# Mask row loaded ahead of the first half of x, one weight cast moved behind the outputs, and the last attention steps and the second modulation split between engines

## The chip, the cores and the metric

One Trainium2 chip, all 8 of its cores, each with the same program on two of the 16 batches (two dies, cores 0 to 3 and 4 to 7). The metric is the device time of one execution in microseconds (us), that of the slowest core; runs are compared by their median. Engines: PE (TensorE, matmuls), PEld (its weight loads), DVE (VectorE), ACT (ScalarE), POOL (GpSimd), SP (SyncE, which here issues almost all DMAs).

## The reference, cut to what matters

```python
x = x + L0(x, cond, Wq, Wo)          # x: (16, 128, 256); cond: 0/1 mask (16, 256)
x = x + L1(x, cond, ada_w, ada_b, qkv_w, qkv_b, out_w, out_b, ffn_w1, ffn_b1, ffn_w2, ffn_b2)

def L0(x, mask, Wq, Wo):             # 8 heads of 16, the same q as query, key and value
    qh = heads(transpose(x) @ Wq.T)
    logits = (0.25 * qh @ qh^T * mask_k + (1 - mask_k) * -1e30) * mask_q
    return transpose((softmax(logits) @ qh) @ Wo.T)

def L1(x, t, ...):                   # 16 heads of 128
    shift1, scale1, gate1, shift2, scale2, gate2 = split(t @ ada_w + ada_b, 6)
    x1 = ln(x) * (1 + scale1) + shift1
    q, k, v = split(x1 @ qkv_w + qkv_b)
    x = x + gate1 * ((softmax(q @ k^T / sqrt(128)) @ v) @ out_w + out_b)
    x2 = ln(x) * (1 + scale2) + shift2
    return x + gate2 * (gelu(x2 @ ffn_w1 + ffn_b1) @ ffn_w2 + ffn_b2)
```

All in fp32.

## The kernel before, in words

Each engine has a program of its own, written out in order by hand; engines meet through semaphores (`pe_y`, `dve_ol`, ...) and nothing reorders the work. The sources of the order are the five blocks `sync`, `gpsimd`, `tensor`, `scalar` and `vector` in `build`.

**Loads.** SP issues in this order: first half of `X` (L317), the mask row `mrow` (L318, 2 KB), second half of `X` (L319), `adaw`, `sml`, weight units 0 to 2, `row`, unit 3, and later units 4 to 9, each when its slot of `raw` is free (L315). ACT issues one load, the constants `fst` (L799).

**Start.** DVE copies the mask row into `mrow_r` (L998); PE spreads it over the partitions with a matmul against ones (L532), runs `WARMED` = 2 small matmuls whose result nobody reads (L534), and then `stack(0)` and `stack(1)` (L410), the first products with `X`, which wait for the first half of `X`. DVE makes the keys and queries from them (L929, L1011), and PE makes the scores (`scores`, L424) whose maxima DVE takes (L935). Four groups of four heads go through this, two for each batch.

**Weights.** A product in full precision is made of three: high by high, low by high, high by low (`products`, L289). The high part of a weight piece (128 x 512) is a cast by ACT or DVE (`high`, L786 and L917), the low part is raw minus high on POOL (`low`, L339). A unit has four pieces: queries, keys, values, and the rows of `out_w` for its two heads; the casts of even pieces from unit 3 on are ACT's, those of odd pieces DVE's.

**Attention in L1.** Eight steps j = 0 to 7; step j holds four (head, batch) pairs (`parts`): two heads of one unit in batch 0 and two of an earlier unit in batch 1; step 6 holds unit 7 in batch 0 and unit 5 in batch 1, and step 7 holds units 6 and 7 in batch 1. Per step PE makes scores (`attend`, L628), DVE their maxima (`largest`, L1071), ACT the exponentials (`exponents`, L855), DVE divides by the sums (`normal_probs`, L1076, L1079), PE transposes (`turn_probs`, L638), DVE copies the transposed ones to SBUF (`turned`, L1089), PE multiplies by V (`weigh_values`, L648), ACT takes the high part of the outcome (`outputs` of ACT, L864), DVE its low part (`outputs` of DVE, L1084, into `o_lo`), and PE multiplies both by `out_w` (`result`, again L289), summing all steps in `Yb[0]` and `Yb[1]`. In the last step the low part is made in another way: PE subtracts the high part inside its PSUM bank (L732) and ACT copies the remainder (L887).

**After attention.** DVE forms the new x and its layer norm for one batch (`add_attention`, `normalise_start`, `normalise_end`; L1128 to L1205), PE transposes it (`turn_rows`, L516), ACT scales and shifts it (`modulate`, L793, two instructions of 128 x 128 for a batch), and PE begins the hidden layer (`hidden`, L746), then the layer back (`project_back`).

Of the kernel before, what the change touches and what calls it, by code (L numbers as in the profile page):

```python
# [22 lines left out]
ALU = mybir.AluOpType  # L23
# [34 lines left out]
GUESS = float(0x5f3759df - 2 ** 22 - 2 ** 30)  # L58
WARMED = 2

# [51 lines left out]
def build(nc, x, cond, first, small, rows, ada_w, weights, out):  # L112
# [8 lines left out]
    with top:  # L121
# [79 lines left out]
        def out_bank(j):  # L201
# [22 lines left out]
            "act_o", "pe_oT", "dve_rin", "dve_ctx", "pe_ctxT", "act_ctxT", "dve_ctxT", "pe_out", "dve_x"))  # L224
        pool_cond, pe_rest, act_ol = sem("pool_cond"), sem("pe_rest"), sem("act_ol")
        pe_ada, act_ada, pe_adaT, dve_ada, dve_qb, pe_gate, dve_gate, pool_r1, pool_r2, pool_yg = (sem(n) for n in (
# [73 lines left out]
        with nc.Block() as block:  # L300

            @block.sync
            def _(sp):
                def unit(i):
# [10 lines left out]
                    sp.dma_start(dst, weights[i]).then_inc(l_raw[i % RAW_SLOTS], 16)  # L315

                sp.dma_start(X[:, 0, :], x[:, 0, :]).then_inc(l_x[0], 16)  # L317
                sp.dma_start(mrow[:, :], cond.rearrange("b d -> (b d)").partition_broadcast(1)).then_inc(l_row, 16)  # L318
                sp.dma_start(X[:, 1, :], x[:, 1, :]).then_inc(l_x[1], 16)  # L319
# [14 lines left out]
            def _(pool):  # L334
# [41 lines left out]
                for i in range(EARLY, SPLIT_UNITS):  # L376
                    for p in range(i * PIECES, (i + 1) * PIECES):
                        low(p)
                    if i - EARLY in range(NB):
                        residual(i - EARLY)  # L380
# [22 lines left out]
            def _(pe):  # L403
# [97 lines left out]
                def spread_gates():  # L501
# [8 lines left out]
                    last.then_inc(pe_gate, 1)  # L510

                def turn_rows(use, b):

                    pe.wait_ge(dve_xn, NB * use + b + 1)
                    for k in range(KT):
                        last = nc.tensor.transpose(Nb[use][b][:, k * P:(k + 1) * P], xn[:, b, k * P:(k + 1) * P], ident)  # L516
                    last.then_inc(pe_xn, 1)
# [135 lines left out]
                def result(j, which=range(4)):  # L653

                    pe.wait_ge(*((act_ol, 1) if j == STEPS - 1 else (dve_ol, j + 1)))
                    for i in which:
                        (u, b), hh = parts(j)[i // UH], i % UH
                        pe.wait_ge(pool_lo, low_done(PIECES * u + 3))
                        c0 = 3 * PIECE + hh * DIM
                        first_one = hh == 0 and u == 0  # L660
                        last_one = hh == UH - 1 and u == UNITS - 1
                        last = products(Yb[b][:, 0:DIM], lambda k: o_hi[:, j % 2, i * T:(i + 1) * T],
                                        lambda k: o_lo[:, j % 2, i * T:(i + 1) * T], weight(high_of, u, c0, DIM),
                                        weight(low_of, u, c0, DIM), first_one, last_one, range(1))
                        if last_one:
                            last.then_inc(pe_yb, 1)
                    if j < STEPS - 2 and i == 3:
                        last.then_inc(pe_y, 1)
# [22 lines left out]
                for j in range(STEPS - 2):  # L691
# [19 lines left out]
                    else:  # L711
# [21 lines left out]
                                 skip_group_check=True).then_inc(pe_rest, 1)  # L733
                result(j, ahead)
                turn_rows(1, 0)
                result(j, behind)

# [25 lines left out]

                raw_landed(pe, W1_UNIT)
                for b in range(NB):
                    pe.wait_ge(act_m, NB + b + 1)
# [10 lines left out]
            def _(act):  # L777
# [10 lines left out]
                def modulate(use, b, shift, scale):  # L788

                    act.wait_ge(dve_ada, 5 if use else 2)  # L790
                    act.wait_ge(pe_xn, NB * use + b + 1)
                    for k in range(KT):
                        last = nc.scalar.activation(mod[:, k, b * T:(b + 1) * T], Nb[use][b][:, k * P:(k + 1) * P],  # L793
                                                    ACT.Identity, bias=ada[:, shift + k, b:b + 1],
                                                    scale=ada[:, scale + k, b:b + 1])
# [112 lines left out]
            def _(dve):  # L908
# [171 lines left out]

                def outputs(j):

                    dve.wait_ge(act_oh, j + 1)
                    dve.tensor_tensor(o_lo[:, j % 2, :], out_bank(j)[:, :], o_hi[:, j % 2, :].bitcast(F32),  # L1084
                                      ALU.subtract).then_inc(dve_ol, 1)
# [18 lines left out]
                for j in range(1, STEPS - 2):  # L1104
                    largest(j)
                    high(2)
                    normal_probs(j)
                    values((j + 1,), None)
                    outputs(j - 1)
                    keys((j + 2,), None)  # L1110
                    turned(j)
                j = STEPS - 1
                last_values(0)
                largest(j - 1)
                normal_probs(j - 1)
                largest(j)
                outputs(j - 2)
                turned(j - 1)
                last_values(1)
                normal_probs(j)  # L1120
# [27 lines left out]
                normalise_start(dve, ln[0], x2[:, 0, :], 1, dve_x2, 1)  # L1148
                normalise_end(dve, ln[0], x2[:, 0, :], xn[:, 0, :], 1).then_inc(dve_xn, 1)
                add_attention(1)  # L1150
                normalise_start(dve, ln[1], x2[:, 1, :], 1, dve_x2, 2)
# [112 lines left out]
```

## Time and profile before

| | us |
|---|---|
| median of 3 runs (lowest to highest) | 119.9 (119.86 to 120.13) |
| the profiled execution's own time | 119.38 |
| its span, slowest of 8 cores | 117.6 |
| spans of the 8 cores | 116.5 to 117.6 |

| engine | busy us | share of the span | instructions |
|---|---|---|---|
| PE | 109.5 | 93% | 905 |
| PEld | 96.8 | 82% | 905 |
| DVE | 83.8 | 71% | 177 |
| ACT | 58.0 | 49% | 167 |
| POOL | 54.6 | 46% | 57 |

The span runs from the first to the last instruction of a core; the execution's own time is 1.8 us longer. Start times in the profile count from the start of the span. The chain of waits (the work that ended last, followed back) lies on PE for 70% of the span, DVE 13%, DMA 7%, ACT 5%.

### The profile page before, as it was taken

The page shows a single profiled execution, that of the slowest core. Times are in us where ns is not written, and L with a number is a line of the kernel's source. Part 1 is how long each engine was busy: PE and PEld are TensorE (multiplying, and loading weights), DVE is VectorE, ACT ScalarE, POOL GpSimd, SP SyncE. Part 2 cuts the span into 40 slices and gives each one's busy share as a digit, 9 for nine tenths or more (in the row PEclk, how much of TensorE's full clock was granted, in tenths as well). Part 3 has the DMA queues.
Part 4 walks back from the last instruction along what each step waited for, and adds up shares of the span by engine and source line. Part 5 has one row for each costly group of instructions (what it writes and reads, how often), then busy time and mean ns, then how long its engine had stood idle before and what let it go on. Part 6 is the DMA issues. An engine that isn't in the chain of part 4 may idle for free.

```text
span 117.6 us, 2396 instructions; the slowest of 8 cores (116.5 to 117.6 us)
## 1 busy us (share of the span) xinstructions
PE 109.5 (93%) x905; PEld 96.8 (82%) x905; DVE 83.8 (71%) x177; ACT 58.0 (49%) x167; POOL 54.6 (46%) x57
## 2 busy tenths in 40 slices
PE   7799999999999999988999999999999897899980
PEld 3566565665899999968999999999998885899980
DVE  2258748686786998895995976949867776673671
ACT  4303558664732945660760663626625652582710
POOL 3000466000009597999949559288195001079200
PEclk9999999999999999999999999999999999999999
DMA  3799999971000059999681190000000000000002
GB/s 94 155 341 319 335 321 355 421 275 61 3 0 3 0 123 335 276 268 276 184 293 42 25 309 28 0 0 0 0 6 0 0 0 0 6 6 3 0 2 87
DMA packets 2734, 14.54 MB, mean 124 GB/s; under 512 B 289, under 2 KB 1057, under 8 KB 1314
## 3 DMA queue, kind: packets, MB, share of 16 engines
q1 hardware_dynamic: 2578, 14.25, 38.3%
q8 instruction: 7, 0.11, 0.4%
q10 hardware_dynamic: 144, 0.14, 0.3%
q14 instruction: 5, 0.04, 0.1%
HBM read 14.12 MB, written 0.26 MB: 122 GB/s over the span
## 4 chain that ended last, share of the span: by engine, by line
PE 70%; DVE 13%; DMA 7%; ACT 5%; issue 1%; POOL 1%; SPq 0%; ACTq 0%
PE bank L289 29%; PE bank L746 6%; DMA raw<-in_weights 5%; PE bank L424 5%; PE bank L628 5%; PE bank L648 5%; PE bank L451 3%; PE bank L586 3%; DVE mx L935 3%; PE bank L436 3%; ACT V L855 2%; PE bank L410 2%; DMA mrow<-in_cond 2%; DVE V L1079 2%; DVE nm L1071 2%; DVE q_hi L1084 2%
## 5 line engine op out<-in xcount | busy, mean ns | idle before, releaser
L339 POOL TENSOR_TENSOR w_lo<-raw,w_hi 128x512 fp32r<-128x512 f32 x21 | 26.3, 1280 | 26.3 <-DVE xn L1205 15.6
L855 ACT ACTIVATE V<-bank,nm 128x128 f32<-128x128 f32 x32 | 11.3, 366 | 20.7 <-DVE nm L1071 20.7
L289 PE MATMUL bank<-last_hi,q_hi 128*128 128x256 f32 x64 | 12.8, 296 | 1.9 <-DVE q_hi L1084 1.2
L289 PE MATMUL bank<-mod_hi,w_hi 128*128 128x256 f32 x48 | 13.9, 290 | 0.0
L289 PE MATMUL bank<-mod_hi,w_lo 128*128 128x256 f32 x48 | 13.5, 281 | 0.0
L289 PE MATMUL bank<-mod_lo,w_hi 128*128 128x256 f32 x48 | 13.5, 280 | 0.0
L935 DVE TENSOR_REDUCE mx<-bank 128x2 fp32r<-128x512 f32 x16 | 10.0, 684 | 4.4 <-PE bank L424 4.4
L339 POOL TENSOR_TENSOR last_lo<-raw,last_hi 128x512 fp32r<-128x512 f32 x9 | 12.4, 1381 | 1.4 <-ACT last_hi L786 1.4
L811 ACT ACTIVATE pt<-bank 128x512 f32<-128x512 f32 x16 | 8.5, 597 | 9.0 <-PE bank L436 8.9
L289 PEld LDWEIGHTS bank<-last_hi,q_hi 128*128 128x128 f32 x64 | 9.7, 189 | 2.9 <-DVE q_hi L1084 2.0
L848 ACT ACTIVATE Q<-bank,qb_s 128x256 f32<-128x256 f32 (+1 forms) x20 | 7.4, 436 | 6.6 <-PE bank L289 5.2
L1071 DVE TENSOR_REDUCE nm<-bank 128x4 f32<-128x512 f32 x8 | 5.5, 690 | 7.1 <-PE bank L628 7.0
L289 PE MATMUL bank<-w_hi,mod_hi 128*128 128x256 f32 x32 | 9.9, 309 | 0.0
L289 PEld LDWEIGHTS bank<-mod_hi,w_lo 128*128 128x128 f32 x48 | 9.1, 189 | 0.0
L289 PEld LDWEIGHTS bank<-mod_hi,w_hi 128*128 128x128 f32 x48 | 9.0, 189 | 0.0
L289 PEld LDWEIGHTS bank<-mod_lo,w_hi 128*128 128x128 f32 x48 | 9.0, 188 | 0.0
L289 PE MATMUL bank<-last_lo,q_hi 128*128 128x256 f32 x32 | 9.0, 280 | 0.0
L289 PE MATMUL bank<-w_hi,mod_lo 128*128 128x256 f32 x32 | 8.9, 280 | 0.0
L289 PE MATMUL bank<-w_lo,mod_hi 128*128 128x256 f32 x32 | 8.9, 279 | 0.0
L786 ACT CAST w_hi<-raw 128x512 fp32r<-128x512 f32 x15 | 8.5, 623 | 0.0
L628 PE MATMUL bank<-K,Q 128*128 128x128 f32 x64 | 8.4, 274 | 0.0
L648 PE MATMUL bank<-mask,V 128*128 128x128 f32 x64 | 8.4, 274 | 0.0
(136 smaller groups left out, 276.2 us busy)
## 6 DMA issues: line engine op xcount, KB each, us to landing
raw<-in_weights SPq DMA_DIRECT2D x10, 1024.0 KB, 9.2
adaw<-in_ada_w SPq DMA_DIRECT2D x1, 1536.0 KB, 8.9
row<-in_rows SPq DMA_DIRECT2D x1, 1536.0 KB, 21.9
X<-in_x SPq DMA_DIRECT2D x2, 128.0 KB, 2.9
out<-ctxT SPq DMA_DIRECT2D x2, 128.0 KB, 1.9
fst<-in_first ACTq DMA_DIRECT2D x1, 132.0 KB, 2.7
sml<-in_small SPq DMA_DIRECT2D x1, 90.0 KB, 8.8
mrow<-in_cond SPq DMA_DIRECT2D x1, 2.0 KB
```

Source lines behind the costliest of these rows:

```text
L289: last = nc.tensor.matmul(bank, l(k), r(k), start=(start and i == 0), stop=(stop and i == len(terms) - 1))
L339: pool.tensor_tensor(low_of(unit, c0, PIECE), raw_piece(p), high_of(unit, c0, PIECE).bitcast(F32), ALU.subtract).then_inc(pool_lo, 1)
L424: last = nc.tensor.matmul(ring[(4 * n + h) % RING0][:, kt * DIM:(kt + 1) * DIM], k_rows[r, n, kt * P:(kt + 1) * P], q_rows[r, n, 0:DIM], s ...
L628: last = nc.tensor.matmul(score_bank(j)[:, i * T:(i + 1) * T], Q[:, u % KEPT, i % UH, b, :], K[:, u % KEPT, i % UH, b, :], start=True, sto ...
L648: last = nc.tensor.matmul(out_bank(j)[:, i * T:(i + 1) * T], V[:, u % KEPT, b, i % UH * DH:(i % UH + 1) * DH], pT[:, i, :], start=(i == 0 ...
L746: last = nc.tensor.matmul(Hb[n % len(Hb)][:, c % 2 * T:(c % 2 + 1) * T], raw_of(W1_UNIT, k * MLP + c * P, P), mod[:, k, one[b]], start=(k ...
L786: nc.scalar.copy(high_of(unit, c0, PIECE), raw_piece(p)).then_inc(act_hi, 1)
L811: nc.scalar.activation(pt[:, n % 2, h // 2, h % 2, :], ring[i % RING0][:, :], ACT.Exp, scale=DK ** -0.5).then_inc(act_exp, 1)
L848: last = nc.scalar.activation(dst, Qb[:, i * n:(i + 1) * n], ACT.Identity, bias=qb_s[:, h:h + 1], scale=SC)
L855: last = nc.scalar.activation(probs[:, j % 2, i, :], score_bank(j)[:, i * T:(i + 1) * T], ACT.Exp, bias=nm[:, j % 2, i:i + 1], accum_out=s ...
L935: dve.tensor_reduce(mx[:, i % RING0, :], ring[i % RING0][:, :].rearrange("p (k q) -> p k q", k=2), AX_X, ALU.max, negate=True).then_inc(dv ...
L1071: dve.tensor_reduce(nm[:, j % 2, :], score_bank(j)[:, :].rearrange("p (i k) -> p i k", k=T), AX_X, ALU.max, negate=True).then_inc(dve_mx, 1)
```

## The change

1. SP issues the mask row first and the first half of `X` second; `WARMED` goes from 2 to 1.
2. In step j = 1 DVE casts only one piece ahead of the probabilities, and the other (piece 19, the `out_w` rows of unit 4) after `outputs(0)`.
3. In the last steps DVE's `outputs(5)` is cut in two halves of 256 columns, the first (unit 6 in batch 0) ahead of `largest(7)`, the second after `turned(6)`; PE's two halves of `result(5)` wait for one half each. `result(6)` waits for a count that is higher by one because of that.
4. POOL holds the low part of its last piece (35, of `ffn_w2`) until DVE has divided the last probabilities (`dve_p` = 8).
5. In the last step PE makes the products with the high part of the outcome, eight matmuls, ahead of the wait for ACT's low part, then the four with the low part, and only then `turn_rows(1, 0)`; before, all twelve waited for ACT and stood half ahead of and half behind `turn_rows(1, 0)`.
6. The second modulation of batch 0 is divided: ACT makes its first half, DVE its second (a new `tensor_scalar`), from two PSUM banks; the hidden layer waits for both (`dve_mod`).

```diff
-WARMED = 2
+WARMED = 1
...
+                sp.dma_start(mrow[:, :], cond.rearrange("b d -> (b d)").partition_broadcast(1)).then_inc(l_row, 16)
                 sp.dma_start(X[:, 0, :], x[:, 0, :]).then_inc(l_x[0], 16)
-                sp.dma_start(mrow[:, :], cond.rearrange("b d -> (b d)").partition_broadcast(1)).then_inc(l_row, 16)
...
                     for p in range(i * PIECES, (i + 1) * PIECES):
+                        if p == SPLIT_UNITS * PIECES - 1:
+                            pool.wait_ge(dve_p, STEPS)
                         low(p)
...
+                def last_result(term, which=range(4)):
+
+                    for i in which:
+                        (u, b), hh = parts(STEPS - 1)[i // UH], i % UH
+                        pe.wait_ge(pool_lo, low_done(PIECES * u + 3))
+                        o, of = ((o_hi, high_of), (o_hi, low_of), (o_lo, high_of))[term]
+                        last = nc.tensor.matmul(Yb[b][:, 0:DIM], o[:, (STEPS - 1) % 2, i * T:(i + 1) * T],
+                                                of(u, 3 * PIECE + hh * DIM, DIM), start=False, stop=term == 2 and i == 3)
+                    return last
+
                 def turn_rows(use, b):
 
                     pe.wait_ge(dve_xn, NB * use + b + 1)
                     for k in range(KT):
-                        last = nc.tensor.transpose(Nb[use][b][:, k * P:(k + 1) * P], xn[:, b, k * P:(k + 1) * P], ident)
+                        bank = Tb if (use, k) == (1, 1) else Nb[use][b]
+                        last = nc.tensor.transpose(bank[:, k * P:(k + 1) * P], xn[:, b, k * P:(k + 1) * P], ident)
...
-                    pe.wait_ge(*((act_ol, 1) if j == STEPS - 1 else (dve_ol, j + 1)))
+                    halves = j == STEPS - 3 and which[0] or j == STEPS - 2
+                    pe.wait_ge(dve_ol, j + 2 if halves else j + 1)
...
-                        last_one = hh == UH - 1 and u == UNITS - 1
+                        last_one = hh == UH - 1 and (u, b) == (UNITS - 1, 0)
...
-                result(j, ahead)
+                for i in range(4):
+                    last_result(0, (i,))
+                    last_result(1, (i,))
+                pe.wait_ge(act_ol, 1)
+                last_result(2).then_inc(pe_yb, 1)
                 turn_rows(1, 0)
-                result(j, behind)
...
                 raw_landed(pe, W1_UNIT)
+                pe.wait_ge(dve_mod, 1)
...
-                    for k in range(KT):
+                    for k in range(1 if (use, b) == (1, 0) else KT):
                         last = nc.scalar.activation(mod[:, k, b * T:(b + 1) * T], Nb[use][b][:, k * P:(k + 1) * P],
...
-                def outputs(j):
+                def outputs(j, cols=slice(0, 4 * T)):
 
                     dve.wait_ge(act_oh, j + 1)
-                    dve.tensor_tensor(o_lo[:, j % 2, :], out_bank(j)[:, :], o_hi[:, j % 2, :].bitcast(F32),
+                    dve.tensor_tensor(o_lo[:, j % 2, cols], out_bank(j)[:, cols], o_hi[:, j % 2, cols].bitcast(F32),
                                       ALU.subtract).then_inc(dve_ol, 1)
...
                     largest(j)
-                    high(2)
+                    high(1 if j == 1 else 2)
                     normal_probs(j)
                     values((j + 1,), None)
                     outputs(j - 1)
+                    if j == 1:
+                        high(1)
                     keys((j + 2,), None)
                     turned(j)
                 j = STEPS - 1
                 last_values(0)
                 largest(j - 1)
                 normal_probs(j - 1)
+                outputs(j - 2, slice(0, 2 * T))
                 largest(j)
-                outputs(j - 2)
                 turned(j - 1)
+                outputs(j - 2, slice(2 * T, 4 * T))
                 last_values(1)
...
                 normalise_end(dve, ln[0], x2[:, 0, :], xn[:, 0, :], 1).then_inc(dve_xn, 1)
+                dve.wait_ge(dve_ada, 5)
+                dve.wait_ge(pe_xn, NB + 1)
+                dve.tensor_scalar(mod[:, 1, 0:T], Tb[:, P:2 * P], ada[:, SCALE2 + 1, 0:1], ada[:, SHIFT2 + 1, 0:1],
+                                  ALU.mult, ALU.add).then_inc(dve_mod, 1)
                 add_attention(1)
```

The order of work at three places. Line numbers are those of each kernel's own file; the new one's are higher by up to 21.

DVE in step j = 1, from `largest(1)` to `keys` of unit 3 (`w_hi` and `last_hi` are the casts of pieces 17 and 19, `V<-V,rinv` the probabilities, `q_hi<-bank,q_hi` the outputs). Before:

```order
L1071 TENSOR_REDUCE nm<-bank 128x4
L917 CAST w_hi<-raw 128x512
L917 CAST last_hi<-raw 128x512
L1076 RECIPROCAL rinv<-sums 128x4
L1079 TENSOR_TENSOR V<-V,rinv 128x512
L1067 TENSOR_TENSOR V<-bank,row 128x512
L1084 TENSOR_TENSOR q_hi<-bank,q_hi 128x512
L1047 TENSOR_TENSOR K<-bank,sml 128x512
```

Now:

```order
L1089 TENSOR_REDUCE nm<-bank 128x4
L935 CAST w_hi<-raw 128x512
L1094 RECIPROCAL rinv<-sums 128x4
L1097 TENSOR_TENSOR V<-V,rinv 128x512
L1085 TENSOR_TENSOR V<-bank,row 128x512
L1102 TENSOR_TENSOR q_hi<-bank,q_hi 128x512
L935 CAST last_hi<-raw 128x512
L1065 TENSOR_TENSOR K<-bank,sml 128x512
```

The second cast moved from ahead of the reciprocal to behind the outputs, and stands ahead of the keys of unit 3.

DVE from `normal_probs(6)` to `outputs(6)` (`nm` are the maxima of step 7, `mask<-bank` is `turned(6)`, `V<-bank,row` is `last_values(1)`). Before:

```order
L1079 TENSOR_TENSOR V<-V,rinv 128x512
L1071 TENSOR_REDUCE nm<-bank 128x4
L1084 TENSOR_TENSOR q_hi<-bank,q_hi 128x512
L1089 COPY mask<-bank 128x512
L1053 TENSOR_TENSOR V<-bank,row 128x256
L1076 RECIPROCAL rinv<-sums 128x4
```

Now:

```order
L1097 TENSOR_TENSOR V<-V,rinv 128x512
L1102 TENSOR_TENSOR q_hi<-bank,q_hi 128x256
L1089 TENSOR_REDUCE nm<-bank 128x4
L1107 COPY mask<-bank 128x512
L1102 TENSOR_TENSOR q_hi<-bank,q_hi 128x256
L1071 TENSOR_TENSOR V<-bank,row 128x256
L1094 RECIPROCAL rinv<-sums 128x4
```

The outputs became two of half the width, one ahead of the maxima and one behind the copy.

PE from the subtraction in the last step to the hidden layer (`last_hi`, `last_lo` are the rows of `out_w`, `q_hi` holds the outcome's high and low part, L516 and L529 are `turn_rows(1, 0)`). Before:

```order
L732 MATMUL bank<-q_hi,minus_r 128x512
L289 MATMUL bank<-last_hi,q_hi 128x256 x2
L289 MATMUL bank<-last_lo,q_hi 128x256
L289 MATMUL bank<-last_hi,q_hi 128x256 x2
L289 MATMUL bank<-last_lo,q_hi 128x256
L516 MATMUL bank<-fst,xn 128x128 x2
L289 MATMUL bank<-last_hi,q_hi 128x256 x2
L289 MATMUL bank<-last_lo,q_hi 128x256
L289 MATMUL bank<-last_hi,q_hi 128x256 x2
L289 MATMUL bank<-last_lo,q_hi 128x256
L746 MATMUL bank<-xm,raw 128x128 x16
```

Now:

```order
L746 MATMUL bank<-q_hi,minus_r 128x512
L520 MATMUL bank<-last_hi,q_hi 128x256
L520 MATMUL bank<-last_lo,q_hi 128x256
...
L520 MATMUL bank<-last_hi,q_hi 128x256 x4
L529 MATMUL bank<-fst,xn 128x128 x2
L763 MATMUL bank<-xm,raw 128x128 x16
```

The twelve products stand together ahead of the transposes, those with the low part last; the line "..." stands for three more pairs like the one above it.

## Rows read from the trace of the kernel before

**Rows 1.** Windows: busy time (x instructions) of PE, PEld, DVE, ACT, POOL; granted clock; DMA.
```profile
54.00:86.00 32.00, 32.00 (x279) 32.00 (x278) 24.85 (x38) 15.87 (x52) 22.06 (x19) 1.00 0.30 98
```

**Rows 2.** Chain of waits at the start, core 2: start us, length us, what.
```profile
0.74 0.38 SPq L317
...
1.17 2.26 DMA mrow<-in_cond
...
4.72 0.32 PE bank L534 x2
5.04 1.81 PE bank L410 x4
...
7.28 2.07 PE bank L424 x16
```

**Rows 3.** View by source line, L317 and L319: issue to landing of X's halves.
```profile
DMA to landing us min/median/max: 2.5/2.5/2.5
...
DMA to landing us min/median/max: 3.2/3.2/3.2
```

**Rows 4.** Chain of waits of core 7, the first scores.
```profile
7.37 1.12 PE bank L424 x16
```

**Rows 5.** Chain of waits, step j = 1, core 2.
```profile
49.47 1.44 DVE last_hi L917
...
51.03 1.02 DVE V L1079
...
52.65 0.61 DVE q_hi L1084
```

**Rows 6.** Timeline, step j = 1: start, length, engine, line, what, [idle before <-releaser].
```profile
49.15 1.48 POOL L339 TENSOR_TENSOR last_lo<-raw,last_hi 128x512 fp32r<-128x512 f32 x1
...
51.64 1.00 POOL L350 TENSOR_TENSOR oT<-oT,X 128x256 f32<-128x256 f32 x1
...
52.10 0.66 PE L638 MATMUL bank<-fst,V 128*128 128x128 f32 x4 [0.30 <-DVE V L1079]
...
53.30 0.50 PE L289 MATMUL bank<-last_hi,q_hi 128*128 128x256 f32 x2 [0.54 <-DVE q_hi L1084]
```

**Rows 7.** View by source line, L917 and L1079: ns min/median/max, first and last start.
```profile
L917 DVE CAST last_hi<-raw x6: 412/1493/1515, 44.8 to 80.8; 128x512 fp32r<-128x512 f32 x6
...
L1079 DVE TENSOR_TENSOR V<-V,rinv x8: 691/856/1695, 40.5 to 92.6; 128x512 f32<-128x512 f32 x8
```

**Rows 8.** Timeline, steps 6 and 7.
```profile
88.41 1.27 POOL L339 TENSOR_TENSOR last_lo<-raw,last_hi 128x512 fp32r<-128x512 f32 x1
...
89.20 1.02 DVE L1079 TENSOR_TENSOR V<-V,rinv 128x512 f32<-128x512 f32 x1
...
90.43 0.60 PE L638 MATMUL bank<-fst,V 128*128 128x128 f32 x4
...
91.35 0.68 DVE L1089 COPY mask<-bank 128x512 f32<-128x512 f32 x1
...
91.48 0.50 PE L289 MATMUL bank<-last_hi,q_hi 128*128 128x256 f32 x2 [0.45 <-DVE q_hi L1084]
...
91.95 0.41 DVE L1053 TENSOR_TENSOR V<-bank,row 128x256 f32<-128x256 f32 x1
...
92.30 1.05 PE L648 MATMUL bank<-mask,V 128*128 128x128 f32 x8
```

**Rows 9.** Chain of waits, from the last low part to the hidden layer.
```profile
97.83 0.59 ACT q_hi L887
...
99.91 0.82 ACT xm L793 x2
```

**Rows 10.** Timeline of DVE, the norm of batch 0 and the start of batch 1.
```profile
98.91 0.41 DVE L1205 TENSOR_SCALAR xn<-ctx,ln_mean_var,ln_rstd 128x256 f32<-128x256 f32 x1
...
100.63 0.42 DVE L1128 TENSOR_TENSOR ctxT<-bank,gate 128x256 f32<-128x256 f32 x1 [1.30 <-PE bank L289]
```

**Rows 11.** View by source line, L793: ns min/median/max.
```profile
L793 ACT ACTIVATE xm<-bank,ada x8: 449/454/458, 29.6 to 106.8; 128x128 f32<-128x128 f32 x8
```

More of the change, by code:

```diff
@@ L224, in build @@
             "act_o", "pe_oT", "dve_rin", "dve_ctx", "pe_ctxT", "act_ctxT", "dve_ctxT", "pe_out", "dve_x"))
-        pool_cond, pe_rest, act_ol = sem("pool_cond"), sem("pe_rest"), sem("act_ol")
+        pool_cond, pe_rest, act_ol, dve_mod = sem("pool_cond"), sem("pe_rest"), sem("act_ol"), sem("dve_mod")
         pe_ada, act_ada, pe_adaT, dve_ada, dve_qb, pe_gate, dve_gate, pool_r1, pool_r2, pool_yg = (sem(n) for n in (
```

## The prediction

> **What bounds the kernel now.** I read the chain of waits first, then the timeline where the chain leaves PE, then single lines for durations. The chain begins with SP's issue of X's first half, goes on with the landing of the mask row, and then through PE [rows 2]: the mask row, second in SP's queue, opens the program, and what follows it at the start moves with it. In the middle the chain leaves PE once, in step j = 1, through two casts, the probabilities and the outputs on DVE [rows 5]; PE stands idle twice there, 0.30 us before `turn_probs(1)` and 0.54 before `result(0)` [rows 6]. From 54 to 86 us PE is busy for 32.00 of 32.00 us [rows 1]: nothing on another engine matters there, but whatever reaches PE earlier is passed on whole. After 86 us the chain goes back and forth between DVE, PE and ACT [rows 8, 9], and each step of it counts. So the change touches three places that set the end (start, step 1, last steps), and PE joins them rigidly.
>
> **The start.** With the mask row first, its load is issued at 0.74 and not at 1.17 [rows 2]: 0.43 us. Of the two warming matmuls one goes, half of 0.32 [rows 2]: 0.16. `stack(0)` could then start 0.59 earlier, at 4.45 and not at 5.04 [rows 2]. It now also waits for X's first half, issued second, at about 1.17; the two halves land 2.5 and 3.2 us after issue [rows 3], so at 3.7 to 4.4: just in time. Nothing else in SP's queue changes its place, since the second half stays third. I take **0.5**: 0.59 less a margin for a late landing on the slowest core. The ends: 0.1, if X lands at 4.9, and 0.6. From there on this stretch is a chain of PE and DVE, and the next weight load is issued on a signal from POOL that moves with it.
>
> The removed matmul could cost something. The sixteen products of the first scores take 2.07 us on core 2 and 1.12 on core 7 [rows 2, 4], the same work at about half and at full pace: the lower level of TensorE's clock (1.2 GHz) and the upper (2.4 GHz). The slowest core already does all of them at the lower level, so a later rise costs nothing there; it would cost 0.95 in every later round of scores that it still covers. I charge nothing and make a rival of it. The Trainium skill (TensorE: Matmul & The Clock Gate, What's actually happening) says that the lower clock is the default and that activity releases it; by that rule, taking work away speaks against this edit. No run here shows yet whether one small matmul matters, since both paces occur with two.
>
> **Step j = 1.** The moved cast takes 1.44 on the chain [rows 5]; its wait does not vanish but is replaced. `normal_probs(1)` now comes right behind the first cast, which ends near 49.5 [rows 5], but POOL works on a low part until 49.15 + 1.48 = 50.63 [rows 6]. How such a meeting ends is seen in step 6: the POOL piece ends at 88.41 + 1.27 = 89.68, and the probabilities, started at 89.20, end at 90.22, 0.54 later [rows 8]; alone they take 0.69 [rows 7]. So here they end at 50.63 + 0.54 = 51.17, not at 51.03 + 1.02 = 52.05 [rows 5]: 0.88 earlier. Values and outputs follow in the same steps; the outputs end at 52.65 + 0.61 - 0.88 = 52.38 [rows 5]. PE has its probabilities before it wants them (it was ready 0.30 before 52.10 [rows 6]), and `result(0)` starts 0.88 earlier, near 52.4 and not at 53.30 [rows 6]. The moved cast, from 52.4 on, meets POOL's two residual instructions, the last of which (1.00 long now [rows 6]) should end near 52.6; it ends about 0.3 behind that, the keys of unit 3 take 0.61 like other copies of that width [rows 5], so they are there at 53.5, and `attend(2)` is due when the twelve products of `result(0)` are through, at 53.8. I take **0.88**. POOL wants the moved piece only after three other low parts of 1.27 each [rows 8]; its use is two steps away. The ends: 1.05, if PE goes from `turn_probs(1)` to `result(0)` without a stop, and 0.1, if the cast meets a whole low part (rival 1).
>
> The Trainium skill (SBUF — State Buffer, Who interferes with whom) says that DVE's casts, and its instructions with two SBUF inputs, share a port pair with GpSimd as an exclusive lock: the second to start waits for the first to end. The trace agrees: a cast takes 0.41 at its shortest and 1.49 at the median [rows 7]. By bandwidth sharing alone the moved cast would be slow anywhere; by the lock it depends on which POOL instruction it meets, which is what rival 1 turns on.
>
> **The last steps.** POOL's piece 35 is held, so the probabilities of step 6 lose their meeting with it: the next DVE instruction starts about 0.33 earlier (1.02 less 0.69 [rows 7, 8]). That time pays for the first half of the outputs: half as wide, near 0.41 as another copy of 256 columns [rows 8], started before the previous one has drained. So `largest(7)` starts when it did, and ACT's exponentials with it. `result(5)` no longer waits for DVE (0.45 idle, start at 91.48 [rows 8]) but follows `turn_probs(6)`. DVE's `turned(6)` is next: `turn_probs(6)` ends at 90.43 + 0.60 = 91.03 [rows 8], so it runs from 91.06 to 91.74, not from 91.35 to 92.03 [rows 8], and `weigh_values(6)`, which stood at 92.30 behind `result(5)` [rows 8], starts at 91.88: **0.42**. Behind it the same instructions follow in the same order (high part, low part, `result(6)`, norm of batch 0), and DVE has the second half of the outputs, `last_values(1)` and the probabilities of step 7 done before it is wanted, so the 0.42 reaches xn. That low part of piece 35 runs later, beside DVE work that reads PSUM; PE wants it only in the layer back, behind the whole hidden layer. If that cover were gone it would cost its 1.27 [rows 8].
>
> Making the eight high products ahead of ACT's low part hides ACT's 0.59 [rows 9], but I cost it at nothing: before, xn was ready only at 98.91 + 0.41 = 99.32 [rows 10], and `turn_rows(1, 0)` had to wait for that in any case. The cover is the norm on DVE; once PE is ahead, xn alone is late.
>
> The divided modulation: two ACT instructions take 0.82 [rows 9], one takes 0.45 [rows 11], so **0.37** goes. DVE's half is an operation that the trace of before lacks; it is half as wide as the 0.41 of `xn` [rows 10], so at most 0.41 and below ACT's. It delays batch 1's norm by no more than that, and that norm is free earlier, since it now waits less for PE (1.30 idle before 100.63 [rows 10]). From the hidden layer on PE has its work in the same order as before. Last steps: 0.42 + 0.37 = 0.79, with ends of 0.4 (only one of the two) and 1.2 (all of the 0.45 idle and some restarts too).
>
> **Sum.** 0.5 + 0.88 + 0.79 = 2.17 us off the profiled execution's 119.38 (span 117.6): 117.2. The median of the runs shown is 119.9, 0.52 above that execution, so I forecast 119.9 - 2.17 = **117.7**.
>
> **Rivals.**
> 1. The moved cast meets a whole low part of POOL. Then it ends some 1.27 + 0.3 behind 52.4, the keys come near 54.5, and `attend(2)` waits 0.7; of the 0.88 some 0.15 is left. Sum 1.44, time 118.5. For it: the low parts of unit 4 follow the residuals at once in POOL's program, and the median cast is a long one [rows 7]. Against: POOL's two residual instructions stand just there. Chance 0.2. The lock that the Trainium skill states (SBUF — State Buffer, Who interferes with whom) would produce just this.
> 2. X's first half lands late because the mask row and the constants go ahead: the start gives 0.1, sum 1.8, time 118.1. For it: 3.2 us was seen for the half issued third [rows 3]. Against: the mask row is 2 KB. Chance 0.12.
> 3. Slower: TensorE's clock rises later because less work stands before the first scores. Each further round of scores at the lower pace costs 0.95 (2.07 less 1.12 [rows 2, 4]); three more rounds follow, 2.85 in all, so the change comes out slower only from the third on: 119.9 - 2.17 + 2.85 = 120.6. Against: one core of those shown reaches the upper level before its first scores with nearly the same work. Chance 0.04.
> 4. The edits do what they say, but another wait takes their place in the last steps (DVE's new order makes `result(6)` late) and a late cast adds to it: about 119.7. Chance 0.04, most of it still no slower.
>
> The forecast's own case keeps 0.6.
>
> **How the numbers follow.** Own case 117.2 to 118.2; with rivals 1 and 2 the range reaches 118.8, and downward, with the upper ends (0.6, 1.05, 1.2: sum 2.85), 117.0. So 117.0 to 118.8 for 8 in 10. About 0.2% is what a measurement of this kernel can tell from no change. Faster by more than that: own case, rivals 1 and 2 and a little of 4, 0.93; the same 0.03; slower 0.04.
>
> **What would show it.** Right: the first score products start half a us earlier; no idle of 0.5 on PE ahead of `result(0)`; `attend(2)` not waiting for the keys; the probabilities of step 6 at 0.69; `weigh_values(6)` right behind `turned(6)`; one ACT instruction between `turn_rows(1, 0)` and the hidden layer. Wrong: a PE wait for X, for K of unit 3, or a second round of scores at 2 us; any of these names its rival. A batch-1 norm that comes late for `turn_rows(1, 1)` would break the last step.

## The result and the profile after

The changed kernel takes **116.38 us** (median of 4 runs, 116.36 to 117.67) against 119.94 for the kernel before (4 runs, 119.86 to 120.13): ratio 0.973, 95% interval 0.966 to 0.980. Ratios, and the median core used further down, are of the fast executions alone, while a median time counts all of them, also those in which a die or a core ran some per cent longer. The forecast was 117.7, with a range from 117.0 to 118.8. The direction was right; the gain was 3.6 us, not 2.2, and the time fell below the range. The profiled executions stand at 119.38 and 116.38, their spans at 117.6 (slowest core 2) and 114.6 (slowest core 7); the eight spans now run from 113.6 to 114.6.

One core followed through both traces (core 2, us from the start of its span) tells which stretch gave what:

| mark | before | after | difference | forecast so far |
|---|---|---|---|---|
| first maxima of the scores | 9.37 | 7.35 | -2.02 | -0.5 |
| `result(0)` starts | 53.30 | 50.40 | -2.90 | -1.38 |
| `attend(3)` starts | 62.86 | 60.33 | -2.53 | -1.38 |
| sums of step 6 (reciprocal) | 88.99 | 86.46 | -2.53 | -1.38 |
| `xn` of batch 0 | 98.91 | 95.99 | -2.92 | -1.80 |
| hidden layer starts | 100.86 | 97.60 | -3.26 | -2.17 |
| span | 117.6 | 114.1 | -3.5 | -2.17 |

`attend(3)` is taken from the chain of waits, the other starts from the timeline. The last 0.24 lies behind DVE's last instruction, in the store of the result: from the start of that instruction to the end of the span core 2 takes 2.79 before and 2.55 after, and the eight cores 2.52 to 2.79 and 2.53 to 2.63.

**The start.** The timeline of the changed kernel, core 2:

```profile
0.74 0.34 SPq L317 DMA_DIRECT2D mrow<-in_cond  x1
...
2.10 0.42 DVE L1016 CAST mrow_r<-mrow 1x512 fp32r<-1x512 f32 x1 [0.56 <-DMA mrow<-in_cond]
...
2.90 0.78 PE L545 MATMUL bank<-mrow_r,one_r 128*128 128x512 f32 x1
...
3.81 1.95 PE L412 MATMUL bank<-X,wq_pad 128*128 128x256 f32 x4
...
6.13 1.15 PE L426 MATMUL bank<-Q,K 32*128 32x256 f32 x16 [0.15 <-DVE K L1029]
...
7.35 2.48 DVE L953 TENSOR_REDUCE mx<-bank 128x2 fp32r<-128x512 f32 x4 [0.42 <-PE bank L426]
```

DVE takes the row 1.36 us after its issue (0.74 to 2.10); second in the queue it took 2.26 to landing [rows 2]. PE goes from the constant matmuls into the row's matmul without a stop. Before, it stood idle there, as the timeline of the kernel before shows for the same core, and made the scores at half the pace:

```profile
3.92 0.80 PE L532 MATMUL bank<-mrow_r,one_r 128*128 128x512 f32 x1 [0.68 <-DVE mrow_r L998]
...
7.21 2.09 PE L424 MATMUL bank<-Q,K 32*128 32x256 f32 x16
```

The row's matmul starts 1.02 earlier, the scores 1.08 earlier (7.21 to 6.13), and they take 0.94 less (2.09 to 1.15): together the 2.02 of the table. On cores 0 to 7 the first scores took 1.24, 2.09, 2.09, 1.73, 2.09, 2.09, 1.34 and 1.15 before on the timeline (the chain of waits has 2.07 for core 2 and 1.12 for core 7 [rows 2, 4]); they take 1.15 on every core after.

**Step j = 1.** Timeline of the changed kernel, core 2; it answers to [rows 6]:

```profile
47.13 1.47 POOL L339 TENSOR_TENSOR last_lo<-raw,last_hi 128x512 fp32r<-128x512 f32 x1
...
47.85 1.29 DVE L1097 TENSOR_TENSOR V<-V,rinv 128x512 f32<-128x512 f32 x1
...
50.27 0.63 DVE L935 CAST last_hi<-raw 128x512 fp32r<-128x512 f32 x1
...
50.40 0.50 PE L289 MATMUL bank<-last_hi,q_hi 128*128 128x256 f32 x2 [0.19 <-DVE q_hi L1102]
50.58 3.96 POOL L339 TENSOR_TENSOR w_lo<-raw,w_hi 128x512 fp32r<-128x512 f32 x3
```

The probabilities wait for POOL's low part and end at 49.14, 0.54 behind its end at 48.60: the meeting that the forecast took from step 6. PE's two waits of 0.30 and 0.54 [rows 6] are one of 0.19, and the moved cast takes 0.63. From the first maxima to `result(0)` it is 43.05 instead of 43.93: the forecast 0.88.

**What step 2 takes back.** The chain of waits, core 2, first the kernel before:

```profile
54.98 0.89 PE bank L628 x8
...
61.45 1.41 PE bank L289 x12
62.86 0.89 PE bank L628 x8
```

The same stretch of the chain after the change:

```profile
52.08 0.91 PE bank L641 x8
...
53.61 1.20 DVE w_hi L935
...
58.65 1.68 PE bank L289 x12
60.33 0.89 PE bank L641 x8
```

Before, PE alone carried the chain here. Now it leaves PE in step 2 as it had in step 1. The timeline shows DVE's two casts, its low part of the outcome and the start of `result(1)`, before:

```profile
56.52 1.37 DVE L917 CAST w_hi<-raw 128x512 fp32r<-128x512 f32 x1
...
57.81 0.95 DVE L917 CAST last_hi<-raw 128x512 fp32r<-128x512 f32 x1
...
60.43 0.67 DVE L1084 TENSOR_TENSOR q_hi<-bank,q_hi 128x512 fp32r<-128x512 f32 x1
...
61.20 0.48 PE L289 MATMUL bank<-last_hi,q_hi 128*128 128x256 f32 x2
```

After:

```profile
54.49 1.48 POOL L339 TENSOR_TENSOR last_lo<-raw,last_hi 128x512 fp32r<-128x512 f32 x1
...
54.74 1.52 DVE L935 CAST last_hi<-raw 128x512 fp32r<-128x512 f32 x1
...
57.92 0.68 DVE L1102 TENSOR_TENSOR q_hi<-bank,q_hi 128x512 fp32r<-128x512 f32 x1
...
58.65 0.51 PE L289 MATMUL bank<-last_hi,q_hi 128*128 128x256 f32 x2
```

DVE's two casts, now from 53.61 to 56.26, run beside POOL's low parts and end 0.40 later than before, counted from `attend(2)` on (its first matmul starts at 54.82 before and at 51.92 after). DVE's low part ends at 58.60, PE has nothing left to do, and `result(1)` starts after a stop of 0.10. From `attend(2)` to `attend(3)` it is 8.25 instead of 7.88: 0.37 of the 0.88 is given back. PE is busy for 31.89 of the 32 us that answer to [rows 1].

**Last steps.** Timeline of DVE after the change, core 2, which answers to [rows 8, 10]:

```profile
86.46 0.18 DVE L1094 RECIPROCAL rinv<-sums 128x4 f32<-128x4 f32 x1 [1.57 <-ACT V L873]
86.67 0.69 DVE L1097 TENSOR_TENSOR V<-V,rinv 128x512 f32<-128x512 f32 x1
87.28 0.41 DVE L1102 TENSOR_TENSOR q_hi<-bank,q_hi 128x256 fp32r<-128x256 f32 x1
...
88.54 0.69 DVE L1107 COPY mask<-bank 128x512 f32<-128x512 f32 x1 [0.25 <-PE bank L651]
...
95.99 0.42 DVE L1230 TENSOR_SCALAR xn<-ctx,ln_mean_var,ln_rstd 128x256 f32<-128x256 f32 x1
```

The probabilities take 0.69, and from the reciprocal to `xn` it is 9.53 instead of 9.92 (0.39). From `xn` to the hidden layer it is 1.61 instead of 1.95 (0.34).

### The profile page after: what moved, and what is told of

Its sections match the earlier page's. It is cut to its first block, busy times and chain, and to the rows that moved or that the text cites. A ratio compares the mean times of both kernels' runs of the same rounds, so it can differ in the third digit from the quotient of the medians.

```text
span 114.6 us, 2396 instructions; the slowest of 8 cores (113.6 to 114.6 us)
## 1 busy us (share of the span) xinstructions
PE 107.5 (94%) x904; PEld 95.8 (84%) x904; DVE 83.3 (73%) x179; ACT 57.7 (50%) x166; POOL 54.7 (48%) x57
## 4 chain that ended last, share of the span: by engine, by line
PE 70%; DVE 13%; DMA 9%; ACT 3%; issue 1%; POOL 1%; SPq 0%; DVEq 0%; ACTq 0%
PE bank L289 30%; DMA raw<-in_weights 7%; PE bank L763 6%; PE bank L641 6%; PE bank L661 5%; PE bank L426 4%; PE bank L453 4%; PE bank L599 3%; DVE mx L953 3%; PE bank L438 3%; DMA X<-in_x 2%; PE bank L651 2%; PE bank L412 2%; PE bank L489 1%; ACT V L873 1%
## 5 line engine op out<-in xcount | busy, mean ns | idle before, releaser
L289 PE MATMUL bank<-last_hi,q_hi 128*128 128x256 f32 x56 | 11.1, 295 | 0.8 <-DVE q_hi L1102 0.8
L289 PEld LDWEIGHTS bank<-last_hi,q_hi 128*128 128x128 f32 x56 | 8.5, 189 | 1.3 <-DVE q_hi L1102 1.3
L763 PE MATMUL bank<-xm,raw 128*128 128x128 f32 x64 | 7.5, 276 | 0.7 <-ACT xm L811 0.7
```

The costliest lines, as they stand in the source:

```text
L289: last = nc.tensor.matmul(bank, l(k), r(k), start=(start and i == 0), stop=(stop and i == len(terms) - 1))
L763: last = nc.tensor.matmul(Hb[n % len(Hb)][:, c % 2 * T:(c % 2 + 1) * T], raw_of(W1_UNIT, k * MLP + c * P, P), mod[:, k, one[b]], start=(k ...
```

## The experiments

Each time stands beside that of the kernel before on the same chip. To read terms of a few tenths I also give the **median core**: the median of the eight spans of a run, over the runs; it is 117.25 to 117.35 for the kernel before on three chips.

### The start

The order of the loads alone (`s1_swap`, the kernel before with one edit):

```diff
+sp.dma_start(mrow[:, :], ...)
 sp.dma_start(X[:, 0, :], x[:, 0, :])
-sp.dma_start(mrow[:, :], ...)
```

> The kernel before with the mask row first in SP's queue, and nothing else (two warming matmuls stay). Theory A: without X ahead of it the row lands 0.6 to 0.7 us sooner, PE goes from its constant matmuls to the mask matmul without the pause of 0.67 us, its clock rises ahead of the first scores on every core, and the first scores take 1.1 to 1.2 us instead of 2.07 on the slow cores; the first maxima start near 7.4 instead of 9.37, time about 117.9. Theory B (the load alone, no effect of the clock): the first scores still take about 2.0 on some cores, gain 0.6 to 0.7, time about 119.2.

118.22 against 120.02, ratio 0.982 (0.978 to 0.987); median core 115.38 (-1.87). By the median core one edit gives more than half of the whole gain (3.2). The timeline of core 7:

```profile
2.13 0.41 DVE L998 CAST mrow_r<-mrow 1x512 fp32r<-1x512 f32 x1 [0.59 <-DMA mrow<-in_cond]
...
2.90 0.77 PE L532 MATMUL bank<-mrow_r,one_r 128*128 128x512 f32 x1
...
3.79 2.02 PE L410 MATMUL bank<-X,wq_pad 128*128 128x256 f32 x4
...
6.06 1.15 PE L424 MATMUL bank<-Q,K 32*128 32x256 f32 x16
```

The row's matmul starts at 2.90 on all eight cores with no stop, and the first scores take 1.15 to 1.37.

One warming matmul instead of two, alone (`s2_warm1`) and with the order of the loads (`s3_start`):

```diff
-WARMED = 2
+WARMED = 1
```

> The kernel before with one warming matmul instead of two, mask row still second. Theory A: the pause ahead of the mask matmul stays (0.67 us), so the first scores stay at about 2.0 us on some cores; only 0.1 us goes, time 119.8. Theory B (one matmul fewer is the gain at the start, as it lets X's products start earlier): 0.5 us or more goes, time 119.4 or below. A third: fewer matmuls make the clock rise later, 120.4 or above.

119.82 against 120.02, ratio 1.000 (0.997 to 1.002), median core 117.20: nothing. The pauses ahead of the row's matmul are still there (0.59 to 1.28).

> The kernel before with the whole start edit: mask row first in the queue and one warming matmul, all else as before. With the mask row first alone it was 118.22 against 120.02. Pause theory: first scores at 1.15 us on every core, median 117.7 to 118.3 against about 119.9, ratio 0.981 to 0.986. Forecast's working (issue 0.43 and 0.16 us of matmul): 119.4, ratio 0.996. If the removed matmul takes its own 0.1 to 0.2 us off the path beyond the swap, the spans fall to 115.2 and below; if it holds the clock down, some core shows first scores above 1.3 us.

117.83 against 120.03, ratio 0.982 (0.978 to 0.985), median core 115.35: what the order of the loads gives alone. First scores 1.15 to 1.57. So the removed matmul neither pays nor costs; in its place PE's weight loads wait 0.23 to 0.41 for `X` on six cores (`stack(0)` starts at 3.58 to 3.79, and at 3.79 to 3.80 in `s1_swap`).

Is it the pause that decides the pace of the scores, or the earlier row? `s4_fill` leaves the loads as before and gives PE one more constant matmul to do while it waits:

```diff
-for n in (2 * DIM, P):
+for n in (2 * DIM, P, 160):
```

> The kernel before with one more matmul on constants of 160 columns, which fills PE's pause ahead of the mask matmul; the loads keep their order, two warming matmuls stay. Theory A (the pause is what holds the clock down): the first scores take 1.1 to 1.2 us on every core, the first maxima start near 8.4 instead of 9.37, time 118.9 to 119.1, though work was only added. Theory B (the clock has no part): time as before or 0.1 above it, 119.9 to 120.1.

119.69 against 120.02, ratio 0.996 (0.992 to 0.999), median core 116.35 (-0.9). The row landed late on some cores in spite of it (its matmul starts at 3.84 to 5.61), so the eight cores show short pauses and long ones. Core 0, then core 3, in the timeline of PE:

```profile
3.98 0.79 PE L532 MATMUL bank<-mrow_r,one_r 128*128 128x512 f32 x1 [0.20 <-DVE mrow_r L998]
4.89 1.15 PE L410 MATMUL bank<-X,wq_pad 128*128 128x256 f32 x4
6.71 1.15 PE L424 MATMUL bank<-Q,K 32*128 32x256 f32 x16 [0.45 <-DVE K L1011]
...
4.13 0.80 PE L532 MATMUL bank<-mrow_r,one_r 128*128 128x512 f32 x1 [0.35 <-DVE mrow_r L998]
5.05 2.02 PE L410 MATMUL bank<-X,wq_pad 128*128 128x256 f32 x4
7.42 2.09 PE L424 MATMUL bank<-Q,K 32*128 32x256 f32 x16
```

The row's matmul is 0.15 apart on the two cores, the end of the scores 1.65 (7.86 and 9.51). With the row no earlier than before, cores 0 and 6 (pauses of 0.20 and none) make the scores in 1.15, and their spans are 116.0 and 116.3; the six with pauses of 0.35 to 1.83 have spans of 117.2 to 118.7. One of these (core 5, pause 0.64) makes the scores in 1.27 all the same, so a pause does not always cost the pace. Without one the pace is never lost whole: the longest first scores of a core whose PE did not pause are 1.57 (`s3_start`, core 2), against 2.09 with a pause. The median core gains 0.9 here, of the 1.87 of `s1_swap`, though most cores still pause: at least about half of what the earlier row is worth is the pace, the rest its earlier start.

The other way round, `h1_hole` takes a constant matmul out of the changed kernel:

```diff
-for n in (2 * DIM, P):
+for n in (2 * DIM,):
```

> The changed kernel without the second constant matmul (128 columns, 0.49 us), so that PE pauses for about 0.4 us ahead of the mask matmul; all else as in the changed kernel. Theory A: the first scores take about 2.0 us again on some cores, 0.8 to 0.9 more, time about 117.3. Theory B: time as the changed kernel's, 116.4, or a little below.

117.56 against 120.02, ratio 0.978 (0.973 to 0.984): 0.8 less than the changed kernel gains (2.46, and 3.30 in `a0_again`, each against the kernel before on its own chip), but not in the expected way. The row's matmul starts at 2.52 to 2.88 without a pause; on four cores the pause moved to `X`. The timeline of PE on core 1, whose span is 115.9, and which is the slowest:

```profile
2.61 0.79 PE L545 MATMUL bank<-mrow_r,one_r 128*128 128x512 f32 x1
4.08 2.08 PE L412 MATMUL bank<-X,wq_pad 128*128 128x256 f32 x4 [0.57 <-DMA X<-in_x]
6.51 2.09 PE L426 MATMUL bank<-Q,K 32*128 32x256 f32 x16
```

Core 3 (pause 0.33) takes 1.84 for the scores, cores 4 and 7 (0.16 and 0.22) take 1.15. Of the four cores without a pause three take 1.15 (core 0 with a span of 113.6) and one 1.52.

### Step j = 1

The changed kernel again as an anchor (`a0_again`, no edit), and with the cast put back (`c1_cast_back`):

```diff
-high(1 if j == 1 else 2)
+high(2)
...
-if j == 1:
-    high(1)
```

> The changed kernel itself, unaltered, as the yardstick of this group. 116.4 to 116.8, ratio to the kernel before 0.970 to 0.975; the first scores at 1.1 to 1.2 us on every core; one core now and then late by its unit-4 weights.

116.36 against 119.66, ratio 0.972 (0.969 to 0.975), median core 114.10. Core 2 waits 0.30 for `X` here and is the slowest (115.0); its first scores take 1.15 all the same, as on the other seven.

> The changed kernel with the moved cast put back ahead of the probabilities of step 1. If the cast's place is worth the forecast 0.88 us: PE idles 0.3 and 0.5 us there again on every core, 117.2. If the landing of unit 4's weights is what bounds this stretch on the slowest core (7.8 us in the profile of the changed kernel), most cores lose 0.9 but the slowest loses little, time 116.5 to 116.8. If the moved cast met POOL's lock and cost as much as it freed: no difference on any core.

116.85, ratio 0.978 (0.972 to 0.983), median core 114.55: the cast's place is worth 0.45 to 0.5. PE's waits of 0.32 and 0.54 in step 1 are back, and from the first maxima to `result(0)` it is 43.92 on core 2 again; in step 2 PE has no wait, as before, and from `attend(2)` to `attend(3)` it is 7.87 again. That is 0.88 gained and 0.37 given back, on the typical core.

### The last steps

Outputs of step 5 in one piece again (`o1_whole`), no hold on POOL (`p1_no_hold`), and neither of the two (`q1_neither`; with the outputs whole, PE's wait for `result(5)` goes back to one count too):

```diff
 o1_whole:
-outputs(j - 2, slice(0, 2 * T))
 largest(j)
+outputs(j - 2)
 turned(j - 1)
-outputs(j - 2, slice(2 * T, 4 * T))
...
 p1_no_hold:
-if p == SPLIT_UNITS * PIECES - 1:
-    pool.wait_ge(dve_p, STEPS)
```

> The changed kernel with outputs(5) whole again, behind the maxima of step 7; POOL's hold stays. If the halving gives the forecast 0.42: about 0.4 more, 116.8, with result(5) waiting for DVE as before. Rival: the hold alone already starts everything on DVE 0.33 earlier, result(5) waits only 0.1 us more and the time moves by 0.0 to 0.1, as turned(6) cannot start before PE's transposes in any case.

> The changed kernel with POOL's hold on its last low piece taken out, all else as changed. Forecast's working: the 0.42 us term came from the outputs of step 5 being halved and paid for by the hold; without the hold the probabilities of step 6 meet POOL's piece again (1.02 us and not 0.69), DVE runs 0.33 us later from there, and the whole goes to about 116.4 + 0.3 = 116.7. Rival H (the hold alone carries the last-steps gain, halving does nothing, as the kernel with whole outputs suggests): the whole 0.42 goes, 116.8. Rival N (neither carries it alone; what freed DVE is only that either one is there): 116.4 to 116.5.

> The changed kernel with the outputs of step 5 whole again and POOL's hold taken out, all else as changed. If the forecast's 0.42 us term exists at all, it is gone here: 116.4 + 0.4 = 116.8, whichever of the two carries it, and turned(6) should start about 0.3 to 0.6 us later against the probabilities of step 6 than in the changed kernel. Rival (the last steps gain nothing from DVE's order since PE's transposes set the pace): 116.4 to 116.5.

| | against before | ratio (95%) | median core | reciprocal of step 6 to `xn` |
|---|---|---|---|---|
| before | | | 117.3 | 9.92 |
| changed | 116.36 / 119.66 | 0.972 (0.969 to 0.975) | 114.10 | 9.53 |
| `o1_whole` | 116.45 / 119.66 | 0.972 (0.968 to 0.975) | 114.25 | 9.68 |
| `p1_no_hold` | 116.35 / 120.03 | 0.969 (0.965 to 0.972) | 114.08 | 9.54 |
| `q1_neither` | 116.73 / 120.03 | 0.977 (0.972 to 0.983) | 114.50 | 9.91 |

The last column (core 2) is the sharp one. Without either, all 0.39 is gone; the hold alone keeps 0.24 of it, the halves alone keep 0.38. In `p1_no_hold` the meeting with POOL is back, and is not felt (timeline, core 2):

```profile
86.09 1.27 POOL L339 TENSOR_TENSOR last_lo<-raw,last_hi 128x512 fp32r<-128x512 f32 x1
86.67 0.18 DVE L1092 RECIPROCAL rinv<-sums 128x4 f32<-128x4 f32 x1 [1.57 <-ACT V L871]
86.88 1.04 DVE L1095 TENSOR_TENSOR V<-V,rinv 128x512 f32<-128x512 f32 x1
```

The second modulation wholly on ACT (`m1_act_only`; the wait for `dve_mod`, DVE's half and the second bank go too):

```diff
-for k in range(1 if (use, b) == (1, 0) else KT):
+for k in range(KT):
```

> The changed kernel with the second modulation of batch 0 on ACT alone, from one bank. If the divided modulation gives the forecast 0.37: 0.35 to 0.4 more, 116.8, and the hidden layer starts 0.37 later after the transposes. Rival: DVE's half delays batch 1's norm by what ACT saves, then no difference, 116.4.

116.54 against 119.66, ratio 0.974 (0.971 to 0.977), median core 114.40 (+0.30). The timeline of core 2:

```profile
96.98 0.81 ACT L810 ACTIVATE xm<-bank,ada 128x128 f32<-128x128 f32 x2 [1.49 <-PE bank L529]
...
97.93 1.24 PE L763 MATMUL bank<-xm,raw 128*128 128x128 f32 x9 [1.05 <-ACT xm L810]
```

PE waits 1.05 for it, against 0.70 in the changed kernel: the 0.35 that was forecast as 0.37.

The old order of the last products in the changed kernel (`l1_old_order`):

```diff
+pe.wait_ge(act_ol, 1)
 for i in range(4):
     last_result(0, (i,))
     last_result(1, (i,))
-pe.wait_ge(act_ol, 1)
-last_result(2).then_inc(pe_yb, 1)
-turn_rows(1, 0)
+    last = last_result(2, (i,))
+    if i == 1:
+        turn_rows(1, 0)
+last.then_inc(pe_yb, 1)
```

> The changed kernel with the products of the last step in the old order: PE waits for ACT's low part first, and turn_rows(1, 0) stands between the sixth and the seventh product. Forecast's working: costed at nothing, since xn of batch 0 is late in any case: 116.4 to 116.5. Rival: with xn nearer, PE's wait for ACT's 0.6 us is on the path and the transposes of batch 0 start up to 0.5 us later: 116.6 to 116.9.

116.69 against 120.03, ratio 0.973 (0.970 to 0.976), median core 114.47. By the median core that is 0.3 to 0.4 slower than the changed kernel (114.10; `p1_no_hold` on the same chip has 114.08), though the gain of the slowest core is the same (3.34, and 3.30 in `a0_again`). It is not where the rival had it: from `xn` to the hidden layer it is 1.60, as in the changed kernel. The loss lies 5 us later, in the timeline of core 2:

```profile
102.50 0.20 PEld L529 LDWEIGHTS bank<-fst,xn 128*128 128x128 f32 x2 [0.15 <-DVE xn L1232]
...
103.66 0.19 PEld L289 LDWEIGHTS bank<-last_hi,h_hi 128*128 128x128 f32 x1 [0.22 <-DVE h_lo L298]
```

These weight loads wait 0.15 for `xn` of batch 1 and 0.22 for DVE's `h_lo`; in the changed kernel neither waits. From the first hidden layer to the second it is 7.16 instead of 6.86 (7.15 to 7.16 on the eight cores, 6.86 to 6.89 in the changed kernel). Batch 1's last products end later in the old order, so DVE starts on batch 1 1.72 behind the start of `xn` of batch 0 and not 1.35; two small instructions of the norm then take 0.72 and 0.73 beside POOL's `h_lo`, where the changed kernel has one of 0.71, and `xn` of batch 1 starts 5.85 behind that of batch 0 and not 4.90.

## Why the prediction missed

**The start (forecast 0.5, measured 1.9 to 2.0) is the step that failed.** "With the mask row first, its load is issued at 0.74 and not at 1.17 [rows 2]: 0.43 us" took the row's 2.26 us to landing as fixed. First in the queue it lands in 1.36, so the row's matmul starts 1.02 earlier, and now PE's own work in front of it sets that start. `X` landed at 3.3 to 3.8 (2.2 to 2.7 after its issue), no later than the 3.7 to 4.4 allowed for, so rival 2 fell (of its wait only the 0.30 on one core of `a0_again` was seen). That makes 1.08 of the gain. The other 0.94 is "I charge nothing": I weighed the clock as a cost only (rival 3), since the slowest core made its first scores at the lower pace already. I did not ask what held it there, though the trace showed PE idle 0.68 right ahead of `L532`. With the pause gone, the upper pace is reached before the first scores on all eight cores of the changed kernel; the two cores of `s4_fill` with a pause of 0.20 and none show the same with the row no earlier. The removed matmul, in which I saw the danger, changed nothing (`s2_warm1`, `s3_start`).

The Trainium skill (TensorE: Matmul & The Clock Gate, What's actually happening) says that the lower clock is the default and that activity releases it. The traces agree in this: on core 2 the same sixteen products take 2.09 with a stop of 0.68 in the work ahead and 1.15 without. I read that rule against the edit that removes work and not for the edit that removes a stop. It is not the length of the stop alone: core 7 of the kernel before stopped for 0.77 and still had 1.15.

**Step j = 1 (forecast 0.88, measured 0.88 at `result(0)`, 0.5 at the end).** As far as `attend(2)` the working came out, on seven of eight cores: on core 2 the probabilities end 0.54 behind POOL's piece, the cast ends at 50.90, 0.28 behind POOL's residual, and `attend(2)` does not wait for the keys. What failed is the sentence that whatever reaches PE earlier is passed on whole. In step 2 of the kernel before, DVE's low part of the outcome ended at 61.10 and `result(1)` started at 61.20: DVE was ahead by 0.10 only, and nobody waited. The gain put the two casts of that step, which had not moved in the program, beside other POOL work than before; they end 0.40 later, and `result(1)` starts 6.73 behind `attend(2)` and not 6.38. The meeting that rival 1 put on the moved cast came one step later. The Trainium skill (SBUF — State Buffer, Who interferes with whom) calls the port pair that DVE and GpSimd share an exclusive lock. The trace agrees: the cast at 54.74 takes 1.52 beside a POOL low part that runs from 54.49 to 55.97, and ends 0.29 behind it.

**The slowest core keeps none of it.** After the change it is core 7, where the weights of unit 4 took 7.78 us to land. Its chain of waits:

```profile
39.59 7.78 DMA raw<-in_weights
47.39 1.27 DVE w_hi L935
48.78 1.03 DVE V L1097
51.06 1.69 PE bank L289 x12
```

From the first maxima to `result(0)` it is 43.74 there, not 43.04 to 43.06 as on the other seven, and to `attend(3)` 53.31, as on the eight cores before (53.32 to 53.39), not 52.80 to 52.83. `a0_again` has two such cores (53.34 and 53.29). The issue moved along with POOL's signal as forecast (39.59, and 41.67 on core 2 before). The landing took 6.36 to 7.40 on the six cores before whose chain shows it, and DVE waited up to 0.99 for it there while `result(0)` came no later; on the three late cores it waits 1.05 to 1.37. Why the landing differs between cores, and why only the longer waits cost anything, stays open.

**Last steps (forecast 0.42 + 0.37, measured 0.39 + 0.34).** The sizes held, but not the account of who pays: the hold was to make room for the halves, and with the halves the hold is worth 0.01. The reorder ("I cost it at nothing") is worth 0.3 in the changed kernel, by the median core and the trace: the cover named for it, the norm of batch 0, was the right one for batch 0; batch 1's norm was the one without cover, which the last sentence of the prediction had only named in passing. In the old order the modulation's 0.34 would largely be given back.

**The sum.** On the median core 1.9 (start), 0.45 (cast), 0.4 (last steps of attention) and 0.3 (modulation) make 3.05 of the measured 3.2. Two misses offset each other in part: the start gave 1.4 more than forecast and the cast 0.4 less. The median runs differ by 3.6 and the profiled ones by 3.0: the row's landing when it is second in the queue varies (PE's row matmul starts at 3.85 to 4.53 over the cores of `s2_warm1`, at 2.90 on all of `s1_swap`), and the slowest core decides, so the kernel before had more to lose in a typical run than in the one I profiled. That this spread accounts for the whole 0.6 was not tested.

## What to carry to other kernels

Ask of every small load on the critical path not only when it is issued but how long it takes to land from its place in the queue, and what the engine behind it does in the meantime: on TensorE a short stop before a long run of matmuls can cost more than its length (0.94 on the scores of core 2 here, for a stop of 0.68). Where one wait is mended and the busy engine runs ahead, list the slack of every later result that it waits for: instructions that did not move meet other work now, and 0.40 us of that met a slack of 0.10. Two edits that free the same engine are worth measuring apart and together, since either alone may give nearly all.

## What the runs showed of the hardware that was not expected

- The same 2 KB load could be used 1.36 us after issue as the first of SP's queue and landed after 2.26 as the second, behind 128 KB; as the second it differed between cores by up to 1.8 us (`s4_fill`, from the starts of its matmul, 3.84 to 5.61).
- Sixteen small products took 2.09 or 1.15 us, while the windows view gives a granted clock of 1.00 for both stretches (core 2 of the kernel before and of the changed one). The level, 1.2 or 2.4 GHz, has to be read from the duration of equal instructions there.
- The 1 MB loads of unit 4 took 6.36 to 7.78 us. Waits of DVE for them of up to 0.99 us cost nothing before, one of 1.36 cost 0.7 at `result(0)` after, and that core was the slowest.
